# Where the maximum splits and the routing of an adaLN, covariance-attention and mixture-of-experts block run, and how its PSUM banks are shared out

## What was changed

The key matmuls rotate over four PSUM banks in place of three (five at the end, as before), the query matmuls over three all the way in place of four after the first 21; the last query of a step is issued ahead of its last key. VectorE splits the maxima of units 0 to 3 only, GpSimd those of units 4 to 15. For batches 0 to 2 GpSimd also does the routing: choices, one-hot rows, masks, weights, slots and counts; VectorE keeps the top-2 search, and copies the ranks out of PSUM. ScalarE normalises all four tiles of these batches in the second norm, where VectorE did two. GpSimd issues each batch's eight scatters in two halves with a split between. The last batch stays as it was.

```diff
-        BACK_BANKS, WIDE_BANKS = (0, 1, 2), (0, 1, 2, 3, 4)
-        EARLY_BANKS, FRONT_BANKS, LATE_BANKS = (3, 4, 5), (3, 4, 5, 7), (5, 7)
+        BACK_BANKS, WIDE_BANKS = (0, 1, 2, 7), (0, 1, 2, 7, 3)
+        FRONT_BANKS, LATE_BANKS = (3, 4, 5), (4, 5)
...
-        FOUR = 21
         LATE = front_turn["query", QUERIES - 1] + 1
         WIDE = -(-back_turn["key", (QUERIES - LEAD) // HU * HU] // len(BACK_BANKS)) * len(BACK_BANKS)
 
         def front_bank(*work):
 
             turn = front_turn[work]
-            if turn < FOUR:
-                return EARLY_BANKS[turn % len(EARLY_BANKS)]
             if turn < LATE:
-                return FRONT_BANKS[(turn - FOUR) % len(FRONT_BANKS)]
+                return FRONT_BANKS[turn % len(FRONT_BANKS)]
...
+        def xn2_written(eng, n):
+
+            eng.wait_ge(xn2_act, n + 1)
+            if n >= B - 1:
+                eng.wait_ge(xn2_ok, n - B + 2)
+
+        def split_max(eng, ops, u):
+
+            whole = neg_max[:, u % 2, :].rearrange("p (w c) -> p w c", w=SIDES)
+            high, low = max_pair[:, u % 2, :, 0, :], max_pair[:, u % 2, :, 1, :]
+            eng.wait_ge(max_ok, (u + 1) * QT)
+            if u >= 2:
+                eng.wait_ge(max_t, u - 1)
+            if ops is nc.vector:
+                ops.tensor_tensor(high, whole, whole, ALU.max).then_inc(mhi_ok, 1)
+            else:
+                ops.tensor_copy(high, whole).then_inc(mhi_ok, 1)
+            eng.wait_ge(mhi_ok, u + 1)
+            ops.tensor_tensor(low, whole, high, ALU.subtract).then_inc(mlo_ok, 1)
...
+            def split_part(b, full, rest, part):
+
+                link(nc.gpsimd.tensor_copy(part[:, 0], full))
+                link(nc.gpsimd.tensor_tensor(rest, full, part[:, 0], ALU.subtract))
+                link(nc.gpsimd.tensor_copy(part[:, 1], rest))
+                nc.gpsimd.tensor_tensor(part[:, 2], rest, part[:, 1], ALU.subtract).then_inc(split_ok[b], 1)
...
+            def choose(b):
+
+                wide = [P, 2, TB, NE]
+                pool.wait_ge(topi_ok, b + 1)
+                if b > 0:
+                    pool.wait_ge(gexp_ok, b)
+                nc.gpsimd.tensor_tensor(gap[:, :], top[:, :, 1], top[:, :, 0], ALU.subtract).then_inc(gap_ok, 1)
+                link(nc.gpsimd.tensor_copy(choice_f[:, :, :], top_i[:, :, 0:2].rearrange("p t k -> p k t")))
+                nc.gpsimd.tensor_copy(routed[:, b % 2, :, FIRST], choice_f[:, 0, :])
+                link(nc.gpsimd.tensor_tensor(chosen[:, :, :, :], expert_of[:, None, None, :].broadcast_to(wide),
+                                             choice_f[:, :, :, None].broadcast_to(wide), ALU.subtract))
+                nc.gpsimd.tensor_scalar(chosen[:, :, :, :], chosen[:, :, :, :], 0.0, None, ALU.is_equal).then_inc(chosen_ok, 1)
+                pool.wait_ge(chosen_ok, b + 1)
+                if b > 0:
+                    pool.wait_ge(place_mm, b)
+                nc.gpsimd.tensor_tensor(mask[:, :, :], chosen[:, 0], chosen[:, 1], ALU.add).then_inc(mask_ok, 1)
+
+            def weigh(b):
+
+                pool.wait_ge(gexp_ok, b + 1)
+                nc.gpsimd.tensor_scalar_add(gap_den[:, :], gap_exp[:, :], 1.0).then_inc(den_ok, 1)
+                pool.wait_ge(den_ok, b + 1)
+                nc.gpsimd.tensor_tensor(routed[:, b % 2, :, W1], gap_den[:, :], minus_one[:, :], ALU.pow).then_inc(w1_ok, 1)
+                pool.wait_ge(w1_ok, b + 1)
+                nc.gpsimd.tensor_tensor(routed[:, b % 2, :, W2], routed[:, b % 2, :, W1], gap_exp[:, :], ALU.mult
+                                        ).then_inc(w2_ok, 1)
+
+            def slots_of(b):
+
+                pool.wait_ge(pos_used, b + 1)
+                nc.gpsimd.tensor_scalar(over[:, :, :], rank_f[:, :, :], float(CAP), float(NOWHERE), ALU.is_gt, ALU.mult)
+                link(nc.gpsimd.tensor_tensor(place[:, :, :], rank_f[:, :, :], slot0[:, None, :].broadcast_to([P, TB, NE]), ALU.add))
+                nc.gpsimd.tensor_tensor(place_ok[:, :, :], place[:, :, :], over[:, :, :], ALU.add).then_inc(placed_ok, 1)
+                pool.wait_ge(placed_ok, b + 1)
+                nc.gpsimd.tensor_tensor(pick[:, :, :, :], chosen[:, :, :, :], place_ok[:, None, :, :].broadcast_to([P, 2, TB, NE]),
+                                        ALU.mult).then_inc(pick_ok, 1)
+                pool.wait_ge(pick_ok, b + 1)
+                link(nc.gpsimd.tensor_tensor(pick4[:, :, :, :], pick[:, :, :, 0:4], pick[:, :, :, 4:8], ALU.add))
+                link(nc.gpsimd.tensor_tensor(pick2[:, :, :, :], pick4[:, :, :, 0:2], pick4[:, :, :, 2:4], ALU.add))
+                nc.gpsimd.tensor_tensor(dest_f[:, :, :], pick2[:, :, :, 0], pick2[:, :, :, 1], ALU.add).then_inc(dest_sum, 1)
+                pool.wait_ge(dest_sum, b + 1)
+                nc.gpsimd.tensor_copy(dest[:, b % 2, :].rearrange("p (k t) -> p k t", k=2), dest_f[:, :, :]).then_inc(dest_ok, 1)
+
+            def count_up():
+
+                link(nc.gpsimd.tensor_tensor(count2[:, :, :], mask[:, 0:2, :], mask[:, 2:4, :], ALU.add))
+                link(nc.gpsimd.tensor_tensor(count[:, :], count2[:, 0, :], count2[:, 1, :], ALU.add))
+                link(nc.gpsimd.tensor_tensor(carry[:, :], carry[:, :], count[:, :], ALU.add))
+                nc.gpsimd.tensor_copy(carry_b[:, :], carry[:, :]).then_inc(carryb_ok, 1)
+
+            def scatter(job, choices=(0, 1)):
...
+                for k in choices:
...
+            split_max(pool, nc.gpsimd, G)
+            next_values(0, G - 1)
             for b in range(1, B):
-                job = JOBS[b - 1]
-                next_values(b - 1, G - 1)
+                u, job = b * G, JOBS[b - 1]
                 if b == 1:
-                    split(3)
+                    split_max(pool, nc.gpsimd, u + 1)
+                    split_qk(3)
                 tokens(b - 1)
+                split_max(pool, nc.gpsimd, u + 2)
                 if b + 1 < B:
                     next_values(b, 0)
                 roots(job)
+                if b == 1:
+                    split_var(3)
+                rows(job)
+                split_max(pool, nc.gpsimd, u + 3)
                 if b + 1 < B:
                     next_values(b, 1)
-                rows(job)
+                choose(b - 1)
                 if b + 1 < B:
+                    split_max(pool, nc.gpsimd, u + 4)
                     next_values(b, 2)
-                scatter(job)
+                weigh(b - 1)
+                slots_of(b - 1)
+                count_up()
+                scatter(job, (0,))
+                if b + 1 < B:
+                    split_max(pool, nc.gpsimd, u + 5)
+                    next_values(b, G - 1)
+                scatter(job, (1,))
...
-                for t in range((t0 + t1) // 2, t1):
+                for t in range(t0 if b < B - 1 else (t0 + t1) // 2, t1):
...
-                _, n, t0, t1, _ = job
+                b, n, t0, t1, _ = job
+                if 0 < n < B:
+                    dve.wait_ge(gap_ok, n)
+                    dve.wait_ge(chosen_ok, n)
+                if n == B - 1:
+                    dve.wait_ge(dest_ok, n)
+                    dve.wait_ge(w2_ok, n)
+                    dve.wait_ge(carryb_ok, n)
...
+            def ranks(b):
+
+                dve.wait_ge(place_mm, b + 1)
+                if b > 0:
+                    dve.wait_ge(placed_ok, b)
+                nc.vector.tensor_copy(rank_f[:, :, :], columns(JOBS[b], "place", NE).rearrange("p (t n) -> p t n", n=NE)
+                                      ).then_inc(pos_used, 1)
...
-                    places(JOBS[b - 1])
+                    ranks(b - 1)
...
-                elif (now, r) == (7, 1):
-                    scale_2(done)
...
-                elif (now, r) == (11, 2):
-                    choices(done)
-                    one_hot(done)
-                elif (now, r) == (11, 3):
-                    masks(done)
-                elif (now, r) == (14, 0):
-                    places_kept(done)
-                    weights_den(done)
-                elif (now, r) == (14, 1):
-                    picks(done)
-                    weights_first(done)
-                elif (now, r) == (14, 2):
-                    destinations(done)
-                    weights_second(done)
-                    carry_count(b - 1)
-                elif (now, r) == (14, 3):
-                    destinations_int(done)
-                    carry_add(b - 1)
-                elif (now, r) == (15, 0):
-                    carry_round(b - 1)
...
-                        if n % QT == QT - 1 and n < QUERIES:
-                            split_max(n // QT)
+                        if n % QT == QT - 1 and n < G * QT:
+                            split_max(dve, nc.vector, n // QT)
...
+                        queries(n + 3)
                         keys(u, g, t, 3)
-                        queries(n + 3)
```

(45 more changed lines are left out.)

## The program it belongs to

```python
# x (4, 512, 128); 16 heads of 8; 8 experts, top 2, hidden 256, room for 256 tokens each
h = layernorm(x) * (1 + ca) + sa                      # sa, ca, ga, sb, cb, gb from silu(c) @ wmod
q, k, v = split_heads(h @ Wq), split_heads(h @ Wk), split_heads(h @ Wv)
qc, kc = q - q.mean(-1), k - k.mean(-1)
scores = einsum(qc, kc) / D + q_var[..., :, None] * k_var[..., None, :] / D
x = x + ga * (softmax(scores) @ v) @ Wo               # ga, gb: sign kept, size at least 0.25
h = layernorm(x) * (1 + cb) + sb
top_vals, top_ids = top_k(h @ router_w.T + router_b, 2)
top_probs = softmax(top_vals)
for e in range(8):                                    # the first 256 tokens that chose e, in order
    tok, slot = nonzero(top_ids == e, size=256)
    y = ((h[tok] @ W[e]) * silu(h[tok] @ V[e])) @ W_out[e]
    out[tok] += y * top_probs[tok, slot]
return x + gb * out
```

## Baseline

| what | before |
| --- | --- |
| measured time, median of 3 | 310.94 us |
| profiled execution: own time, span | 310.86 us, 309.0 us |
| TensorE matmuls (PE) busy | 254.6 us, 82% |
| VectorE (DVE) busy | 237.2 us, 77% |
| ScalarE (ACT) busy | 177.7 us, 57% |
| GpSimd (POOL) busy | 128.0 us, 41% |
| VectorE row maxima, 256 of 679 ns | 158.8 us |
| ScalarE exponentials, 256 of 601 ns | 136.7 us |

### Its profile

One profiled execution on the slowest core, in us unless ns is written; L12 is line 12 of the kernel. 1 busy time (PEld: TensorE's weight loads), 2 busy tenths in 40 slices (PEclk: granted clock), 3 DMA queues, 4 the chain that ended last, 5 costly groups with the idle time before them and its releaser, 6 DMA issues.

```text
span 309.0 us, 5182 instructions
## 1 busy us (share of the span) xinstructions
PE 254.6 (82%) x1622; PEld 111.0 (36%) x1622; DVE 237.2 (77%) x639; ACT 177.7 (57%) x355; POOL 128.0 (41%) x151
## 2 busy tenths in 40 slices
PE   6768796989888898999998999999988697999200
PEld 5334231211221232322232322232316597799100
DVE  4977798999999999999999999999322550344146
ACT  3354253876888879687778777878893220233000
POOL 7224755998003923004603103704007854066600
PEclk9598798897999999999999999999999979999855
DMA  7254200167611351012353352500000001401185
GB/s 203 56 193 148 84 0 1 36 199 293 238 58 59 117 174 58 3 57 80 128 193 97 104 191 71 170 2 1 4 0 20 8 9 26 123 34 51 47 256 151
DMA packets 30074, 28.93 MB, mean 94 GB/s; under 512 B 5023, under 2 KB 24926, under 8 KB 29792
## 3 DMA queue, kind: packets, MB, share of 16 engines
q1 hardware_dynamic: 25712, 25.12, 25.3%
q0 software_dynamic: 1536, 2.05, 2.0%
q10 hardware_dynamic: 2800, 1.44, 1.6%
HBM read 15.12 MB, written 14.52 MB: 96 GB/s over the span
## 4 chain that ended last, share of the span: by engine, by line
PE 39%; DVE 31%; issue 9%; POOL 8%; ACT 7%; DMA 5%; POOLq 1%; SPq 0%; ACTq 0%
DVE neg_max L961 17%; PE ps L1448 12%; PE ps L1436 10%; ACT probs L804 5%; PE ps L1425 4%; POOL choice_rows L681 4%; POOL slot_rows L644 3%; DVE xn L896 2%; PE ps L1346 2%; PE ps L1367 2%; DVE max_pair L973 1%; PE ps L1330 1%; DMA qk<-choice_rows 1%; PE ps L1633 1%; DMA x_sb<-in_L_attn_x 1%
## 5 line engine op out<-in xcount | busy, mean ns | idle before, releaser
L961 DVE TENSOR_REDUCE neg_max<-ps 128x1 f32<-128x512 f32 x256 | 158.8, 679 | 4.6 <-PE ps L1425 4.1
L804 ACT ACTIVATE probs<-ps 128x512 f32<-128x512 f32 x256 | 136.7, 601 | 37.1 <-PE ps L1436 36.9
L1436 PE MATMUL ps<-q_op,k_op 56*128 56x512 bf16 x256 | 79.1, 391 | 10.9 <-ACT probs L804 7.9
L1425 PE MATMUL ps<-k_op,q_op 54*128 54x512 bf16 x256 | 83.1, 395 | 3.8 <-DVE neg_max L961 2.7
L1448 PE MATMUL ps<-probs,v_op 128*32 128x512 f32 x512 | 69.2, 613 | 2.1 <-ACT probs L804 2.1
L1436 PEld LDWEIGHTS ps<-q_op,k_op 56*128 56x128 bf16 x256 | 18.9, 94 | 88.7 <-ACT probs L804 74.8
L644 POOL DMA_INDIRECT slot_rows<-routed,dest x32 | 31.7, 991 | 43.0 <-DVE dest L1132 34.5
L1425 PEld LDWEIGHTS ps<-k_op,q_op 54*128 54x128 bf16 x256 | 19.6, 94 | 27.8 <-DVE neg_max L961 23.6
L1377 PE MATMUL ps<-ident 128*128 128x128 f32 x191 | 25.7, 296 | 3.2 <-DMA slot_rows<-routed,dest 1.6
L541 POOL COPY v_op<-v_raw 128x128 f32<-128x128 f32 x16 | 4.5, 291 | 53.0 <-PE ps L1448 47.7
L1377 PEld LDWEIGHTS ps<-ident 128*128 128x128 f32 x191 | 24.0, 155 | 4.3 <-issue 2.7
(11 more groups left out here) (168 smaller groups left out, 309.6 us busy)
## 6 DMA issues: line engine op xcount, KB each, us to landing
q_op<-q_stack SPq DMA_DIRECT2D x32, 108.0 KB
k_op<-k_stack SPq DMA_DIRECT2D x32, 108.0 KB
choice_rows<-sq SPq DMA_DIRECT2D x2, 1024.0 KB, 7.3
q_stack<-qk_part SPq DMA_DIRECT2D x4, 384.0 KB, 2.5
k_stack<-qk_part SPq DMA_DIRECT2D x4, 384.0 KB, 2.5
slot_rows<-xn SPq DMA_DIRECT2D x2, 528.0 KB, 3.9
probs<-slot_rows SPq DMA_DIRECT2D x4, 264.0 KB, 3.8
x_sb<-in_L_attn_x SPq DMA_DIRECT2D x4, 256.0 KB, 4.7
```

The costliest lines, as they stand in the source:

```text
L804: nc.scalar.activation(probs[:, t % 2, h, :], ps[:, back_bank("key", n), :], ACT.Exp).then_inc(exp_ok, 1)
L961: nc.vector.tensor_reduce(out=neg_max[:, n // QT % 2, col:col + 1], in_=ps[:, front_bank("query", n), :], axis=AX.X, op=ALU.max, negate=Tr ...
L1425: mm(ps[:, front_bank("query", n), :], q_op[rows, u % G, h % HS, t * P:(t + 1) * P], k_op[rows, u % G, h % HS, :], start=True, stop=True). ...
L1436: mm(ps[:, back_bank("key", n), :], k_op[rows, g, h % HS, t * P:(t + 1) * P], q_op[rows, g, h % HS, :], start=True, stop=True).then_inc(ke ...
```

## On the chip

Run time went up by 0.62%.

The kernel became slower: 313.22 us (median of 14 runs) against 311.24 us before (14 runs beside them), a ratio of 1.0062 with a 95% interval of 1.0034 to 1.0089. All ratios here leave out executions in the slower of two states of a kernel's time, so they are not the quotient of the medians. The profiled execution took 313.67 us, with a span of 311.8 us where the kernel before had 309.0.

What follows compares the result with a forecast made beforehand. The prediction took VectorE to set the pace during the row maxima, with TensorE next. It summed 310.9 - 6 (row maxima) + 2 (batch 2's routing at the end) to about 307 us, and predicted 306.8 us, range 303.5 to 310.5.

Steps and rivals of the forecast that it cites:

- was to pay 6 us: Up to about 212 us, while the row maxima run: a gain of 6 us counted on, of at most about 7.
- VectorE sets the pace of the row maxima: During the 256 row maxima, to about 212 us: VectorE busy 14.83 and 14.86 us of two 15 us stretches.
- Some 14 us: From 75 to 212 us: VectorE work leaving the path, splits 6.2 us, tiles nearly 2, routing about 2.9 per batch.
- TensorE's idle time, 5%, bounds the gain at 7 us: Over the 137 us to 212 us: TensorE, next after VectorE, idles 5%, so no more than about 7 us.
- A third query bank is enough to keep VectorE fed: Query matmuls during the row maxima: three query banks suffice for VectorE, while a fourth key bank helps TensorE; no size given.
- ScalarE takes six more tiles without becoming the limit: During the row maxima: ScalarE, busy near 12 of 15 us, can take six more normalised tiles without becoming the limit.
- The cost at the end: Behind the row maxima: batch 2's routing on GpSimd delays its scatter and the last batch's work by some 2 us.
- The way to slower that I named: GpSimd splits stuck behind row products or scatters hold TensorE, 1 us for each of twelve units, about 313 us; slower 0.14.

## Looking back

### Why the prediction was wrong

**Main cause.** The kernel went from 311.24 to 313.22 us because the routing of batch 2 on GpSimd makes the end 2.75 us longer (76.28 to 79.03 us behind the attention's last exponential), while the attention, which was to pay 6 us, paid nothing: its last exponential started at 232.76 us before and at 232.79 after. With that batch's routing alone back on VectorE the kernel took 310.75 us, 0.9994 of the kernel before. With the bank shift, the ScalarE tiles and batch 2's routing all undone it took 309.39 us, 0.9874 of the kernel before (0.9766 to 0.9982). So moving the splits and the routing of batches 0 and 1 off VectorE is worth something, and the other parts gave it back.

A batch has 16 steps of four row maxima; step times below are from the start of a step's first row maximum to the next step's, in batch 2.

- **VectorE sets the pace of the row maxima: right for the kernel before.** It was busy 47.06 of 47.40 us of batch 2. The row maxima run on to 216.9 us, though, not to about 212 as I had read.
- **"Some 14 us" leave it, for splits, tiles and routing: mis-sized.** I added the lengths of the instructions. They overlap on VectorE: a row maximum has a length of 0.68 us and the next starts 0.60 us after it, and a split that I priced at 0.52 us lengthened a plain step by 0.42 (2.81 against 2.39 us). What left VectorE was 2.84 us in batch 2 (47.06 to 44.22 us busy), and 9.9 us in the whole execution (237.2 to 227.3), part of that behind the row maxima, where it is free.
- **TensorE's idle time, 5%, bounds the gain at 7 us: a wrong reading.** TensorE's busy time is not its work: for the same 297 or 298 matmul records the profile shows it busy 44.65 us of batch 2 before, and 41.99 in the kernel with banks, tiles and batch 2's routing undone, which has the same matmuls. A query or key matmul has a record of 0.38 us, but the next can start 0.22 us after it (186.97 and 187.19 us in the kernel after), so the same matmuls count for more when they come one by one. The Trainium skill's "Perfetto Trace Analysis", section "Identifying the Most-Contended Engine", says that the matmul busy share is no good measure of how near TensorE is to its limit; the two busy times, 44.65 and 41.99 us, agree.
- **"A third query bank is enough to keep VectorE fed": the step that failed first.** With three banks the third query of a step waits for the last maximum of the step before, and on an in-order TensorE the values and the fourth query stand behind it. That ring takes 2.49 us where four maxima take 2.39. With the bank shift and the new place of the last query undone in the changed kernel, plain steps went back to 2.39 and the batch from 46.97 to 46.39 us; the two alone in the kernel before lengthened the batch from 47.37 to 48.26 us. No run changed the query banks alone; that they are what holds the step is read from the waits. The same page of the Trainium skill, "Perfetto Trace Analysis", says under "Optimization Strategy" that a gap that repeats on the engine that should be saturated can mean too few buffers for the next tile; the trace agrees, with 0.10 us in a plain step.
- **"ScalarE takes six more tiles without becoming the limit": the second step that failed.** Its share of busy time was no guide. Four tiles in a row, 0.39 us apart, held the next exponential back; the keys waited for their banks, the queries behind the keys, and VectorE for the queries: step 9 took 4.57 us in place of 3.17. With two of the four tiles back on VectorE it took 3.50 and the batch 46.20 us. With the banks undone as well the batch took 45.62: the two costs add (0.58 + 0.77 = 1.35 us, 46.97 - 1.35 = 45.62). Even then the attention, from its first to its last exponential, took 177.42 us where the kernel before took 179.93: 2.5 of the 6 us that I counted on. Batch 1 took 47.78 us there, with VectorE's tiles held by GpSimd (last section) and the granted clock at 0.72 from 120 to 126 us.
- **What neither explains.** Step 10, with the router's matmuls, takes 3.22 us in every kernel but the one before, where it takes 2.49, probably because VectorE's own lateness at step 8 (3.85 us) let TensorE get ahead. Three or four banks hold at most one step of queries, so a step costs about what its slowest engine needs in it: steps 8 to 10 together took 9.51 us before, 10.39 after, and 9.21 with two tiles back on VectorE. That step 10 stays long was not taken apart by a run of its own.
- **The cost at the end, batch 2's routing on GpSimd: right in mechanism, 2 us forecast, 2.75 measured.** From the copied ranks GpSimd needs 2.5 us to the slots (229.15 to 231.69) and 1.0 us more for the counts, which stand ahead of the scatter in its list; VectorE needed 1.4 us to the slots (228.84 to 230.21). The scatter started 2.30 us later, and the roots of the last batch right behind it, 2.29 us later. Another 0.35 us came between these roots and the last batch's scatter, where its router matmuls met the lower clock level (granted clock 0.50 from 247.0 to 250.5 us); those of the kernel before were done at 246.7 us, ahead of its own stretch at 0.51. First the last router matmuls before, then after:

```profile
246.13 0.58 PE L1497 MATMUL ps<-rwT,h2T 128*128 128x8 f32 x4 [0.31 <-ACT h2T L777]
```

```profile
249.05 0.99 PE L1558 MATMUL ps<-rwT,h2T 128*128 128x8 f32 x4
```

- **The way to slower that I named, splits on GpSimd that hold TensorE at the transpose of the maxima, about 313 us, gave the time by luck and not the reason.** No split on GpSimd held TensorE: the transpose never waited for it, and from batch 1 on no key matmul waited for the DMA that brings the split maxima. The waits of the kernel after show only the transpose's own issue in front of its weight load:

```profile
PEld ps L1517 <- issue: 2.9, 13, 0.2
```

**Open.** Batch 0 took 43.15 us before, 44.50 after, and between 41.98 and 44.01 in the five other kernels measured. Two things differ there, and I did not separate them from the banks. TensorE was partly at the lower of its two clock levels: the granted clock was 0.61 from 55 to 60 us after and 0.91 before, with values matmuls of 1.06 us after, and 0.62 later on; but before it fell a second time (0.89 from 60 to 75 us). And TensorE's keys waited longer for the DMA that brings a unit's maxima, here split on VectorE in both kernels (waits from 50 to 97 us, first before, then after: total, times, longest):

```profile
PE ps L1436 <- DMA q_op<-max_part: 2.8, 1, 2.8
```

```profile
PE ps L1498 <- DMA q_op<-max_part: 3.5, 2, 2.0
```

Measured from the first exponential, this batch's 1.35 us used up what batches 1 to 3 gained together (0.25 us), and a start that was 1.08 us earlier in this execution hid the rest.

### What to carry to other kernels

Price what leaves a saturated engine by the distance from start to start in the trace, not by the lengths of its instructions, and look step by step at what the next engine in the ring needs: with three or four buffers, as here, the slowest engine of a step sets it, and average shares say little. Before a bank is taken from one stage for another, follow the ring through the in-order queue in between once, adding up starts. Work whose own engine is free should stay there when the engine it would move to feeds the end, as GpSimd's scatters did.

### What the runs showed that was not expected

A VectorE instruction can be held by a GpSimd instruction that runs beside it. In the kernel before, the second half of a split, 0.17 us as a rule, took 1.21 us when it met the row products. First VectorE's timeline, then GpSimd's, both of the kernel before:

```profile
169.73 1.21 DVE L973 TENSOR_TENSOR max_pair<-neg_max,max_pair 128x16 bf16<-128x16 f32 x1
```

```profile
169.63 1.28 POOL L633 TENSOR_TENSOR routed<-routed,mod_row 128x512 f32<-128x512 f32 x1
```

Step 8 was 1.25 us shorter after (3.85 to 2.60 us), more than the split's own 0.42 us, so most of it was this hold: a gain that I had not counted. Little of it came through: steps 8 to 10 together took 9.51 us before and 9.21 at best, with two tiles back on VectorE. In the kernel with banks, tiles and batch 2's routing put back, VectorE's two tiles of batch 1 took 1.87 us where the kernel before has 0.59, beside GpSimd's variance split (again VectorE's timeline, then GpSimd's):

```profile
117.75 1.87 DVE L1117 TENSOR_SCALAR xn<-x_sb,mv,rstd 128x128 f32<-128x128 f32 x2
```

```profile
117.71 0.60 POOL L573 CAST var_part<-var_rest 64x512 bf16<-64x512 f32 x1
118.39 1.15 POOL L574 TENSOR_TENSOR var_part<-var_rest,var_part 64x512 bf16<-64x512 f32 x1
```

The Trainium skill's "SBUF — State Buffer", section "Who interferes with whom", states that VectorE and GpSimd share a pair of ports as an exclusive lock, for VectorE instructions with two SBUF inputs or in a two-port mode. The trace agrees in the first case, two SBUF inputs, with 1.21 us in place of 0.17; of the second the runs show the hold, 1.87 us, and not the mode. Row maxima, which read PSUM, kept 0.68 us beside GpSimd's work.
